# q's rotation ahead of the attention's low part, both heads' projections ahead of P times V, and a reordered start-up

**Profiler page.** The page is one execution under the profiler, slowest core; times in us unless marked ns, Lnnn a source line. Parts: engine busy times, 40 slices in busy tenths (PEclk is TensorE's granted clock), DMA queues, the critical chain, the costliest instruction groups (busy, mean ns, idle before and its releaser), DMA issues.

```text
span 196.7 us, 3162 instructions; the slowest of 8 cores (193.1 to 196.7 us)
## 1 busy us (share of the span) xinstructions
PE 181.9 (93%) x1128; PEld 159.7 (81%) x1128; DVE 144.4 (73%) x287; ACT 93.4 (48%) x215; POOL 94.4 (48%) x54
## 2 busy tenths in 40 slices
PE   7693999999989999998999899999999899998992
PEld 7591799988978878987898799978998889876771
DVE  1765529856959596999599969995967597667825
ACT  2335225936364636463636462665266423465710
POOL 2535719594534573367337634744474440413400
PEclk9888599999999999999999999999999999999999
DMA  4999199953343334332532252232110302000002
GB/s 122 274 207 372 51 284 303 347 170 107 108 160 110 107 107 160 109 107 88 180 107 84 67 206 90 63 97 96 44 66 0 107 12 97 0 0 5 0 0 107
DMA packets 7664, 23.22 MB, mean 118 GB/s; under 512 B 864, under 2 KB 1248, under 8 KB 7648
## 3 DMA queue, kind: packets, MB, share of 16 engines
q1 hardware_dynamic: 7648, 23.01, 36.7%
HBM read 22.49 MB, written 0.52 MB: 117 GB/s over the span
## 4 chain that ended last, share of the span: by engine, by line
DVE 44%; PE 30%; ACT 12%; DMA 7%; issue 4%; SPq 2%; DVEq 0%; ACTq 0%
ACT s_ps L627 9%; DVE rot_q L750 8%; PE y_ps L516 7%; DMA raw_v<-w_v 7%; PE q_ps L347 7%; DVE probs L801 6%; PE y_ps L396 6%; DVE pT_lo L807 4%; DVE q_ps L743 4%; DVE q_full L758 4%; DVE attn_lo L811 4%; DVE minus_max L787 4%; PE pv_ps L500 3%; ACT attn_hi L641 3%; PE pv_ps L347 2%
## 5 line engine op out<-in xcount | busy, mean ns | idle before, releaser
L269 POOL TENSOR_TENSOR wo_lo<-raw_o,wo_hi 128x1024 fp32r<-128x1024 f32 x16 | 38.3, 2391 | 49.7 <-ACT wo_hi L584 49.7
L269 POOL TENSOR_TENSOR wq_lo<-raw_q,wq_hi 128x1024 fp32r<-128x1024 f32 x15 | 36.1, 2405 | 30.5 <-ACT wq_hi L584 30.5
L627 ACT ACTIVATE s_ps<-s_ps,minus_max 128x128 f32<-128x128 f32 x64 | 25.3, 397 | 33.8 <-DVE minus_max L789 33.8
L347 PE MATMUL q_ps<-xT_hi,wq_hi 128*128 128x256 f32 x128 | 31.9, 285 | 3.1 <-DVE q_full L758 2.7
L347 PE MATMUL q_ps<-xT_lo,wq_hi 128*128 128x256 f32 x128 | 30.9, 278 | 0.0
L635 ACT ACTIVATE pT_hi<-s_ps 128x768 fp32r<-128x768 f32 x16 | 13.0, 813 | 33.6 <-PE s_ps L472 33.4
L347 PEld LDWEIGHTS q_ps<-xT_hi,wq_hi 128*128 128x128 f32 x128 | 24.2, 189 | 4.2 <-ACT wq_hi L584 3.9
L750 DVE TENSOR_TENSOR rot_q<-q_ps,tab 64x512 f32<-64x512 f32 x32 | 22.0, 688 | 7.2 <-PE q_ps L347 6.6
L516 PE MATMUL y_ps<-wo_hi,attn_hi 128*128 128x512 f32 x64 | 25.7, 401 | 0.3 <-DVE attn_lo L811 0.3
L516 PE MATMUL y_ps<-wo_hi,attn_lo 128*128 128x512 f32 x64 | 25.3, 396 | 0.0
L516 PE MATMUL y_ps<-wo_lo,attn_hi 128*128 128x512 f32 x64 | 25.3, 395 | 0.0
(11 more groups left out here) (124 smaller groups left out, 372.8 us busy)
## 6 DMA issues: line engine op xcount, KB each, us to landing
raw_q<-w_q SPq DMA_DIRECT2D x16, 512.0 KB, 3.4
raw_o<-w_o SPq DMA_DIRECT2D x16, 512.0 KB, 3.5
raw_k<-w_k SPq DMA_DIRECT2D x8, 256.0 KB, 4.6
raw_v<-w_v SPq DMA_DIRECT2D x4, 512.0 KB, 10.3
x_sb<-x SPq DMA_DIRECT2D x2, 256.0 KB, 3.4
tab<-tables SPq DMA_DIRECT2D x1, 320.0 KB, 9.7
tab<-tables SPq DMA_DIRECT2D x1, 256.0 KB, 7.9
bt<-b_t SPq DMA_DIRECT2D x2, 128.0 KB, 8.7
```

Source lines behind the costliest of these rows:

```text
L269: nc.gpsimd.tensor_tensor(dst, src, hi.bitcast(F32), ALU.subtract).then_inc(done, 1)
L347: yield i, lambda: nc.tensor.matmul(dst, parts[w][:, c, :], xs[:, c, :], start=(i == 0), stop=(i == len(passes) - 1))
L627: a = nc.scalar.activation(s, s, ACT.Exp, bias=minus_max[:, rows, h:h + 1], accum_out=row_sum[:, rows, h:h + 1])
```

**Old kernel.**

| | us |
|---|---|
| median of 3 runs | 198.23 |
| lowest, highest | 197.26, 210.4 |
| the profiled execution's own time | 198.37 |
| its span on the slowest core | 196.7 |
| spans of the eight cores | 193.1 to 196.7 |

**Reference program.**

```python
xn = layernorm(x)
q, k, v = xn @ wq.T, xn @ wk.T, xn @ wv.T       # 32 q heads, 8 k and v heads, 128 wide
q, k = rope(q), rope(k)                          # u * cos + rotate_half(u) * sin
s = q @ k.T / sqrt(128) * scale                  # scale: 0.5 / 1.5 on early keys, for rows from 107 on
attn = softmax(s + causal) @ v                   # each k, v head serves 4 q heads
o = attn @ wo.T
top2 = softmax over the two largest of xn @ router_w.T          # 4 experts
delta = sum_e top2[e] * (xn @ A[e].T) @ B[e].T * 4               # rank 16
out = x + o * silu(delta)
```

**Modification.** The steps 1 to 13: on TensorE both heads of the next projection stand ahead of P times V, on ScalarE both halves of the exponentials ahead of the attention's high part and of the weights' high parts, on VectorE the rotation ahead of the attention's low part. The start-up: pair 1 is projected into a bank of the scores (s_ps[1]) right behind pair 0, the first values' high passes go by halves of the contraction, the second half of w_v goes to a buffer of its own (the former xn and y), and w_v's second low part, the router weights' parts and the experts' parts of B leave VectorE for GpSimd and ScalarE. The routing is written in fewer, wider operations over four steps instead of six.

```diff
...
@@ -208,9 +211,9 @@
             parts = []
             if t + LEAD + 1 < PAIRS:
                 parts.append(("q", t + LEAD + 1))
+            parts.append(("o", t))
             if t % 2 == 1 and (t + 3) // 2 < KV_HEADS:
                 parts.append(("k", (t + 3) // 2))
-            parts.append(("o", t))
             return parts
 
         @block.sync
@@ -233,18 +236,17 @@
                     sp.dma_start(raw_k[:, u % RING, :], w_k[u]).then_inc(k_in[u % RING], 16)
                 else:
                     if u >= 1:
-                        sp.wait_ge(wv_hi_done, 2)
-                        sp.wait_ge(wv_lo_done, 2)
+                        sp.wait_ge(xT_done, TILES)
                     for h in range(2):
                         cols = slice(UNIT * h, UNIT * (h + 1))
-                        sp.dma_start(raw_v[:, cols], w_v[u, :, cols]).then_inc(v_in[h], 16)
+                        sp.dma_start(raw_v[u][:, cols], w_v[u, :, cols]).then_inc(v_in[2 * u + h], 16)
 
             for t in range(TILES):
                 sp.dma_start(x_sb[:, t, :], x[P * t:P * (t + 1), :]).then_inc(x_in[t], 16)
             load("k", 0)
             load("q", 0)
+            load("q", 1)
             sp.dma_start(tab[:, 0:T_COSQ], tables[:, 0:T_COSQ]).then_inc(k_table_in, 16)
-            load("q", 1)
             sp.dma_start(tab[:, T_COSQ:], tables[:, T_COSQ:]).then_inc(tables_in, 16)
             load("v", 0)
             for what, u in (("k", 1), ("q", 2)):
@@ -298,8 +300,12 @@
                 pool.wait_ge(wv_lo_done, 2 * half + h)
                 if half >= 1:
                     pool.wait_ge(v_proj, TILES)
-                low(wv[1][:, chunks].rearrange("p c o -> p (c o)"), raw_v[:, UNIT * h:UNIT * (h + 1)],
+                low(wv[1][:, chunks].rearrange("p c o -> p (c o)"), raw_v[half][:, UNIT * h:UNIT * (h + 1)],
                     wv[0][:, chunks].rearrange("p c o -> p (c o)"), wv_lo_done)
+
+            def split_b():
+                pool.wait_ge(bthi_done, 1)
+                low(bt_lo[:, :], bt[0:ER, :], bt_hi[0:ER, :], bt_done)
 
             nc.gpsimd.memset(minus_half[:, :], -0.5).then_inc(half_done, 1)
             nc.gpsimd.memset(ones[:, :], 1.0).then_inc(ones_done, 1)
...
@@ -320,9 +330,11 @@
             pool.wait_ge(wq_lo_done, 1)
             low_part("q", 1)
             low_values(0, 0)
-            pool.wait_ge(wv_lo_done, 2)
+            low_values(0, 1)
             low_part("k", 1)
             low_part("q", 2)
+            pool.wait_ge(arhi_done, 1)
+            low(ar_parts[1][:, :, :], ar[:, :, :], ar_parts[0][:, :, :], ar_done)
             low_part(*step_parts(0)[0])
             low_values(1, 0)
             low_values(1, 1)
@@ -330,6 +342,8 @@
             for t in range(1, PAIRS):
                 for what, u in step_parts(t):
                     low_part(what, u)
+                if t == ROUTE:
+                    split_b()
 
         @block.tensor
         def _(pe):
@@ -370,9 +384,10 @@
             def project_q(p, h):
                 if h == 0:
                     pe.wait_ge(wq_hi_done, p + 1)
-                    if p >= 1:
+                    if p >= 2:
                         pe.wait_ge(q_ready, p)
-                for i, matmul in project(q_ps[:, SEQ * h:SEQ * (h + 1)], [w[:, p % RING, h] for w in wq]):
+                bank = s_ps[1][:, h, 0:SEQ] if p == 1 else q_ps[:, SEQ * h:SEQ * (h + 1)]
+                for i, matmul in project(bank, [w[:, p % RING, h] for w in wq]):
                     if h == 0 and i == 2 * DC:
                         pe.wait_ge(wq_lo_done, p + 1)
                     mm = matmul()
@@ -397,6 +412,16 @@
                                                   start=(w == 0 and xs is xT_hi and c == 0), stop=(w == 1 and c == DC - 1))
                         if w == 1:
                             mm.then_inc(v_proj, 1)
+
+            def project_first_v():
+
+                for half in range(2):
+                    pe.wait_ge(wv_hi_done, half + 1)
+                    for xs in (xT_hi, xT_lo):
+                        for tile in range(TILES):
+                            for c in range(DC // 2 * half, DC // 2 * (half + 1)):
+                                nc.tensor.matmul(y_ps[tile][:, :], xs[:, c, P * tile:P * (tile + 1)], wv[0][:, c, :],
+                                                 start=(half == 0 and xs is xT_hi and c == 0), stop=False)
 
             def experts_mid():
 
@@ -535,9 +560,9 @@
             project_first_k()
             project_q(0, 0)
             project_q(0, 1)
-            project_v(0, range(TILES), FIRST)
             project_q(1, 0)
             project_q(1, 1)
+            project_first_v()
             project_v(0, range(TILES), LAST)
             scores(0)
             side_work(0)
@@ -550,8 +575,8 @@
                 if t == 1:
                     project_v(1, [0], FIRST + LAST)
                 project_q(t + LEAD, 0)
+                project_q(t + LEAD, 1)
                 prob_value(t - 1)
-                project_q(t + LEAD, 1)
                 if t == 1:
                     project_v(1, [1], FIRST + LAST)
                 else:
...
@@ -666,30 +691,33 @@
             act.wait_ge(wk_hi_done, 1)
             high_part("k", 1)
             high_part("q", 2)
+            act.wait_ge(experts_in, 16)
+            high(ar_parts[0][:, :, :], ar[:, :, :], arhi_done)
             high_part(*step_parts(0)[0])
             values_high(0, 0)
             values_high(0, 1)
-            values_part(1, 0)
             exponents(0, 0)
             exponents(0, 1)
             mid_out()
+            values_part(1, 0)
             values_part(1, 1)
             high_part(*step_parts(0)[1])
             for t in range(1, STEPS):
                 parts = step_parts(t)
                 probs_high(t - 1)
-                for what, u in parts[:-1]:
-                    high_part(what, u)
                 exponents(t, 0)
+                exponents(t, 1)
                 attn_high(t - 1)
-                exponents(t, 1)
                 if t == 1:
                     values_high(1, 0)
-                for what, u in parts[-1:]:
+                for what, u in parts:
                     high_part(what, u)
                 if t == 1:
                     values_high(1, 1)
                 side_out(t)
+                if t == ROUTE:
+                    act.wait_ge(b_in, 32)
+                    high(bt_hi[:, :], bt[:, :], bthi_done)
                 if t == ROUTE + 1:
                     act.wait_ge(gate_shift, 1)
                     nc.scalar.activation(gate[:, :, :], gate[:, :, :], ACT.Exp).then_inc(gate_exp, 1)
...
@@ -755,7 +788,7 @@
                 dve.wait_ge(q_sin, p + 1)
                 if p >= RING:
                     dve.wait_ge(scores_done, p - RING + 1)
-                tt(q_full[:, p % RING], q_ps[:, :].rearrange("p (h t) -> p h t", h=2), rot_q[:, :, :],
+                tt(q_full[:, p % RING], projected(p), rot_q[:, :, :],
                    ALU.add).then_inc(q_ready, 1)
 
             def rotate_k(g):
...
...
+            wide = lambda v: v.unsqueeze(2).to_broadcast([P, TILES, EXPERTS])
+            def route_rank():
+                theirs = mid[:, :, ER:AR].unsqueeze(2).to_broadcast([P, TILES, EXPERTS, EXPERTS])
+                mine = mid[:, :, ER:AR].unsqueeze(3).to_broadcast([P, TILES, EXPERTS, EXPERTS])
+                tt(above[:, :, :, :], theirs, mine, ALU.is_gt)
+                link(tt(tied[:, :, :, :], theirs, mine, ALU.is_equal))
+                dve.wait_ge(lower_done, 1)
+                link(tt(tied[:, :, :, :], tied[:, :, :, :], lower[:, :, :, :], ALU.mult))
+                link(tt(above[:, :, :, :], above[:, :, :, :], tied[:, :, :, :], ALU.add))
+                nc.vector.tensor_reduce(gmax[:, :], mid[:, :, ER:AR], AX.X, ALU.max)
+                link(nc.vector.tensor_reduce(keep[:, :, :], above[:, :, :, :], AX.X, ALU.add))
+                ts(keep[:, :, :], keep[:, :, :], 2.0, None, ALU.is_lt)
+                tt(gate[:, :, :], mid[:, :, ER:AR], wide(gmax[:, :]), ALU.subtract).then_inc(gate_shift, 1)
...
+                link(nc.vector.scalar_tensor_tensor(out=share[:, :, :], in0=gate[:, :, :], scalar=LORA_SCALE / 2, in1=wide(gsum[:, :]),
+                                                    op0=ALU.mult, op1=ALU.mult))
+                m = mid[:, :, 0:ER].rearrange("p t (e r) -> p t e r", e=EXPERTS)
+                link(tt(m, m, share[:, :, :].unsqueeze(3).to_broadcast([P, TILES, EXPERTS, RANK]), ALU.mult))
...
@@ -930,11 +936,6 @@
             sin_q(0)
             cos_q(0)
             add_q(0)
-            last = [w[:, DC // 2:].rearrange("p c o -> p (c o)") for w in wv]
-            dve.wait_ge(wv_hi_done, 2)
-            dve.wait_ge(wv_lo_done, 1)
-            tt(last[1], raw_v[:, UNIT:], last[0].bitcast(F32), ALU.subtract).then_inc(wv_lo_done, 1)
-            split_experts()
             sin_q(1)
             cos_q(1)
             add_q(1)
@@ -952,13 +953,13 @@
                 if t == 2:
```

(39 more changed lines are left out.)

**Predicted.** The prediction took VectorE's chain of waits to bound the steady state, 20.18 us per two pairs. Its terms, -3 + 2.3 + 3 - 0.5, came to about +2 us, less some for overlaps: 199.3 us, range 195.3 to 202.8.

**Effect.** The edit cost 3.0% of the run time.

The changed kernel took 205.99 us in the median of all ten executions against 198.25 us for the kernel before. In some executions of either kernel two or more cores are granted only about 0.82 to 0.93 of the clock and take longer; without these the changed kernel took 203.7 to 204.3 us and the kernel before 197.3 to 198.7 us, and the ratios leave them out. The ratio is 1.0295, with a 95% interval of 1.0272 to 1.0319: slower by 3%. The profiled execution (204.28 us) had a span of 202.5 us on its slowest core, 199.1 to 202.5 us over the eight. The loss does not hang on the clock: the core granted 1.000 of it had a span of 199.1 us, and the core granted 1.000 in the kernel before had 193.1 us.

What follows compares the result with a forecast made beforehand.

Steps and rivals of the forecast that it cites:

- the chain of waits lies almost wholly on VectorE: Steady state: from one key rotation to the next, two pairs on, VectorE's chain takes 20.18 us.
- the sizes of the two waits: Steady state: waits for attn_low behind the rotation cost about 2.3 us at key projections and 3 us at router's turns.
- The key projections: Steady state: they wait for attn_low, bringing 1.42 us into VectorE's loop; two pairs take 20.6 us, costing about 2.3 us.
- The saving: Steady state: exponentials ahead of attn_high take its 0.49 us out of VectorE's wait per pair, 1.0 us per two pairs.
- The router's turns: Pairs 3 and 9: turn, six transposes (0.66 us) and copy (0.81 us) are exposed, about 3 us together.
- The start-up gains: Start-up: pair 1's projection fills TensorE's gap, the clock should hold, first scores start near 24 instead of 29.8 us.
- How much of it would last: Start-up gain: GpSimd's queue and the later attention low part eat into it; about 3 us reach the second key projection.
- The last pairs: End of the steps: the last pairs give back 0.5 us.
- The overlaps: Whole sum: about +2 us is lowered by some for missed overlaps, giving 199.3 us.
- The routing in fewer operations: Steps: the shorter routing lay in the shadow of the exponentials and brings nothing.
- the strongest way to slower: Start-up: values' 16 high matmuls still run at 0.45 us, taking 3 us of the gain; time 202.3 us.

**Why the prediction was right in its mechanism and wrong in its size.**

The measured outcome is 3% slower, and its main cause is one moved line. VectorE does the attention's low part 2.8 us later in each step, behind q's rotation; the side work of the same step, a key projection or one of the router's turns, must wait for it, because it writes the PSUM bank that the low part reads; and all that TensorE has behind it waits too. With only this line put back, the changed kernel took 188.2 us, 5.3% faster than the kernel before; with only this line moved, the kernel before took 225.5 us, 13% slower. Put back in the eight steps with side work alone, it won the full 16 us: the cores at full clock had spans of 183.3 to 184.0 us instead of 199.1 to 202.5. Put back in the five other steps alone, it won about 1 us at most (199.2 to 201.3 us).

The prediction named this wait and forecast 199.3 us, 1 us slower, with a range of 195.3 to 202.8 us. On the slowest core's trace the loss was 5.9 us. Its reading that the chain of waits lies almost wholly on VectorE is loose: of the two steps from 121.93 to 142.11 us in the kernel before, about a sixth lies on ScalarE's exponentials and high part.

- The step that failed: the sizes of the two waits, summed too low. The prediction let the key projections cost 2.3 us over the ten steps and the router's turns 3 us, 5.3 us together; the trace shows 8.0 us.
- The key projections. The prediction put each at its 1.42 us and let 1.0 us be saved by the exponentials, so 20.6 us for two pairs instead of 20.2; five times that difference is 2.1 us and not the 2.3 it wrote. Measured were 21.0 us, 4 us over the ten steps: VectorE was idle 1.79 us at each projection, since one that starts after a wait takes 1.72 us from its first weight load to its last result. The saving was 1.0 us, as forecast.
- The router's turns. It allowed 3 us for both, which is two times its own terms of 0.66 us (the transposes) and 0.81 us (the copy behind them), with nothing for the turn itself. They cost 2.1 us each over the 21.0 us. At the first of them the chain is away from VectorE from 69.39 to 71.32 us, 1.9 us, for the turn, the transposes and ScalarE's copy:

```profile
69.44 0.34 PE pv_ps L438 x2
69.78 0.67 PE s_ps L497 x6
...
70.47 0.82 ACT pT_hi L660
```

- The start-up gains: right in kind. The prediction held that pair 1's projection fills the gap ahead of the value weights, that the clock should hold, and that the first scores start near 24 instead of 29.8 us. The clock was 1.00 from 20 to 30 us, and they started at 25.4 us; the first value weights came 1.0 us later than before (ScalarE takes them at 17.72 instead of 16.68 us). With the start-up changed and the steps in their old order the kernel took 194.0 us, 4.2 less than before.
- How much of it would last: sized too high. It forecast about 3 us at the second key projection, and 2.1 us were left; with the steps in their old order it was 4.5 us. That projection was the first to wait for the low part, 2.48 us, and on the slowest core its twelve matmuls then took 2.94 us at the low clock, where those behind later waits took 1.72.
- The last pairs: it expected 0.5 us back. The tail from the last key rotation on took 34.4 us in both kernels.
- The overlaps: its terms come to 1.8 us, and it took off 0.7 us more "for overlaps I miss", with no row behind it. None showed: the waits followed each other on one chain through both engines.
- The routing in fewer operations brings nothing: right. With the steps in their old order the key rotations stood 101.2 us apart against 101.3 before.

With 2.1 us of the start-up instead of 3, 8.0 us of the waits instead of 5.3, and neither the tail nor the overlaps, the sum is 5.9 us in place of the 1 us forecast. The chance of slower by over 2% was put at 0.17; the strongest way to slower named a clock that stays low in the start-up, which did not happen.

What the prediction did not look at is what the rest of the reordering is worth without this wait. With the line put back two pairs took 19.3 us instead of 20.2, and 71% of the chain lay on TensorE. Against the kernel with the steps in their old order that is 188.2 instead of 194.0 us. The exponentials ahead of the attention's high part were expected to save about as much for two pairs (1.0 us); they and TensorE's order were not timed apart without the wait.

**What to carry to other kernels.**

Before an operation is moved later on an engine, list every instruction of the other engines that waits for it in the same step, also those that only want its buffer; here a shared PSUM bank made a 0.6 us subtraction the gate of a projection, and everything behind it on TensorE waited along. Price such a wait from the first load to the last result of what follows it (1.79 us here) and not by its time in a stream (1.42 us), add every link behind it, and take nothing off for overlaps that no row shows. When a reordering of many lines loses, try it with the suspected line put back: here the kernel without it was 5% faster than before, and one line hid that.

**What the runs showed of the hardware.**

The clock can fall after a wait of 2.5 us, and not on all cores alike. The rows of TensorE's timeline are the key projection of the slowest core behind its first wait. From the second on the starts are 0.21 us apart, at the lower of the clock's two levels; at the higher one they are 0.12 us apart:

```profile
55.87 0.58 PE L361 MATMUL pv_ps<-xT_hi,wk_hi 128*128 128x256 f32 x1 [2.48 <-DVE attn_lo L844]
56.25 0.41 PE L361 MATMUL pv_ps<-xT_lo,wk_hi 128*128 128x256 f32 x1
56.46 0.41 PE L361 MATMUL pv_ps<-xT_hi,wk_hi 128*128 128x256 f32 x1
```

All eight cores had waited 2.48 to 2.50 us there. In the stretch from 50 to 60 us six cores of the changed kernel were granted 0.83 on average and two 1.00, with the same busy time of TensorE (7.5 of 10 us) on all. One of the two at 1.00 did the projection in 1.71 us. Which core falls, these runs do not explain. The Trainium skill says in "TensorE: Matmul & The Clock Gate", section "What's actually happening", that the engine's recent activity opens and closes a gate between 1.2 and 2.4 GHz; by that rule an idle time can cost twice, once itself and once by the clock behind it. The runs agree: with waits of up to 3.4 us the kernel before with the line moved was granted 0.931 to 0.953 over the whole span, and lost 27 us, where 11 to 14 us had been expected without a loss of clock; how much of the rest is the clock was not measured apart.
